# First graph layer: edge attributes loaded into the message slot, node rows added onto them by the gather

**Profile.** The page is one execution under the profiler, slowest core; times in us unless marked ns, Lnnn a source line. Parts: engine busy times, 40 slices in busy tenths (PEclk is TensorE's granted clock), DMA queues, the critical chain, the costliest instruction groups (busy, mean ns, idle before and its releaser), DMA issues.

```text
span 4164.8 us, 43057 instructions
## 1 busy us (share of the span) xinstructions
PE 2018.6 (48%) x11769; PEld 1877.6 (45%) x11770; DVE 1139.8 (27%) x2293; ACT 579.4 (14%) x729; POOL 3151.5 (76%) x3133
## 2 busy tenths in 40 slices
PE   1323233333323332333466665766666666566666
PEld 1323233223323332333365665765656666565565
DVE  2212122222212221222233333333333233333333
ACT  0101011011101110111111111211111121111111
POOL 6777777777777777777577777777777777777776
PEclk9555555555655555565556665566666666666565
DMA  8222222222222222222111111111111111111111
GB/s 140 60 51 60 51 60 60 53 58 60 60 54 59 60 60 51 60 60 60 30 29 32 28 32 30 30 32 32 28 32 32 28 32 32 32 28 32 31 32 26
DMA packets 275090, 188.97 MB, mean 45 GB/s; under 512 B 186961, under 2 KB 197713, under 8 KB 275077
## 3 DMA queue, kind: packets, MB, share of 16 engines
q0 software_dynamic: 100032, 102.63, 13.1%
q1 hardware_dynamic: 134848, 58.67, 5.8%
q10 hardware_dynamic: 40197, 27.53, 2.7%
HBM read 169.17 MB, written 12.87 MB: 44 GB/s over the span
## 4 chain that ended last, share of the span: by engine, by line
POOL 73%; issue 23%; ACTq 1%; DMA 1%; POOLq 1%; PE 0%; DVE 0%; DVEq 0%; ACT 0%
POOL gat L343 73%; ACTq L380 1%; DMA sum<-zeros 1%; POOLq L253 0%; PE z_ps L485 0%; PE sum_ps L478 0%; POOLq L349 0%; PE wide_ps L507 0%; DMA gat<-in_x,idx 0%; DVE x_b L664 0%; DMA gat<-A_dram,idx 0%; DMA B_dram<-AB_b 0%; DVE stats L651 0%; ACT msg L399 0%; DVE hT L685 0%
## 5 line engine op out<-in xcount | busy, mean ns | idle before, releaser
L343 POOL DMA_INDIRECT gat<-A_dram,idx x1563 | 1605.2, 1027 | 505.4 <-issue 505.4
L343 POOL DMA_INDIRECT gat<-in_x,idx x1563 | 1545.3, 989 | 486.6 <-issue 475.7
L478 PE MATMUL sum_ps<-hot,msg 128*64 128x96 f32 (+1 forms) x6272 | 989.1, 344 | 1424.5 <-ACT msg L399 1424.0
L478 PEld LDWEIGHTS sum_ps<-hot,msg 128*64 128x64 f32 (+1 forms) x6272 | 905.5, 211 | 1479.6 <-ACT msg L399 1256.2
L536 PE MATMUL z_ps<-B_win,attr 96*128 96x64 f32 x3136 | 579.8, 365 | 28.3 <-ACT attr L438 28.3
L536 PEld LDWEIGHTS z_ps<-B_win,attr 96*128 96x128 f32 x3136 | 575.1, 283 | 39.8 <-issue 38.8
L399 ACT ACTIVATE msg<-gat 128x512 f32<-128x512 f32 x392 | 245.4, 629 | 2280.7 <-DVE gat L674 1337.1
L526 PE MATMUL wide_ps<-ident,hot 128*96 128x128 f32 x1568 | 330.0, 386 | 440.9 <-DVE hot L622 440.9
L526 PEld LDWEIGHTS wide_ps<-ident,hot 128*96 128x96 f32 x1568 | 258.3, 179 | 488.9 <-DVE hot L622 337.5
L674 DVE TENSOR_TENSOR gat<-gat,attr 128x512 f32<-128x512 f32 x196 | 138.1, 705 | 1179.1 <-DMA gat<-in_x,idx 1179.1
L622 DVE TENSOR_TENSOR hot<-dst_rel,window 128x768 f32<-128x768 f32 x392 | 372.8, 951 | 97.1 <-issue 74.6
(11 more groups left out here) (64 smaller groups left out, 439.0 us busy)
## 6 DMA issues: line engine op xcount, KB each, us to landing
attr<-in_ea SPq DMA_DIRECT2D x196, 256.0 KB
gat<-in_x,idx POOLq DMA_INDIRECT x1563
gat<-A_dram,idx POOLq DMA_INDIRECT x1563
idx<-in_src SPq DMA_DIRECT2D x392, 4.0 KB
B_win<-B_dram SPq DMA_DIRECT2D x196, 24.0 KB, 1.7
sum<-zeros ACTq DMA_DIRECT2D x1, 3209.4 KB
sum<-zeros ACTq DMA_DIRECT2D x1, 3160.0 KB
x_b<-in_x ACTq DMA_DIRECT2D x14, 224.0 KB, 3.0
```

The source lines that it names most:

```text
L343: pool.indirect_dma_start(out=gat[:, u, j * D:(j + 1) * D], out_offset=None, in_=table[:, :], in_offset=bass.IndirectOffsetOnAxis(ap=idx[: ...
L478: mm = pe.matmul(sum_ps[u % 2][0:rows, 0:WIN], msg[:, u, j, 0:rows], hot[:, u, j, :], start=(j == 0), stop=(j == TILES - 1))
```

**Old kernel.**

| what | value |
|---|---|
| time, median of 3 runs | 4175.12 us (4166.1 to 4180.32) |
| span of the profiled execution | 4164.8 us |
| PE busy | 2018.6 us (48%) |
| DVE busy | 1139.8 us (27%) |
| ACT busy | 579.4 us (14%) |
| POOL busy | 3151.5 us (76%) |
| DMA engines, mean busy, 500 to 1000 us / 2500 to 3000 us | 0.25 / 0.16 |
| software DMA queue (the gathers) | 102.63 MB, 13.1% of 16 engines' span |

**Computes.**

```python
def _L0_gnn_ref(x, edge_index, edge_attr, W, b, eps):
    src = edge_index[0]
    dst = edge_index[1]
    msg = jax.nn.relu(x[src] + edge_attr)
    agg = jax.ops.segment_sum(msg, dst, num_segments=x.shape[0])
    h = (1.0 + eps) * x + agg
    out = h @ W.T + b
    return jax.nn.relu(out)

def _L1_gnn_ref(h, e, src, dst, W1, b1, W2, b2):
    x = jnp.concatenate([h[src], h[dst], e], axis=1)
    m = jax.nn.relu(x @ W1 + b1) @ W2 + b2
    return jax.ops.segment_sum(m, dst, num_segments=h.shape[0])

x = _layernorm(x + _L0_gnn_ref(x, edge_index, edge_attr_64, L0_gnn_W, L0_gnn_b, L0_gnn_eps), axis=-1)
x = _layernorm(x + _L1_gnn_ref(x, edge_weight1, src, dst, L1_gnn_W1, L1_gnn_b1, L1_gnn_W2, L1_gnn_b2), axis=-1)
```

**Change tried.** In the first layer the attributes are loaded straight into `gat` once the slot's last relu is done; the gather waits for that load instead of for the relu, and its transfers carry `compute_op=ALU.add`, so that the node row is added onto the attributes in the transfer. VectorE's addition is left out, and the relu waits for the gathers. The second layer's gathers keep the plain form. In the second layer the relu's wait moves, and the wait in `spread_B` counts that layer's own additions.

```diff
@@ sync, load_groups0
-                        sp.wait_ge(added[u], m)
+                        sp.wait_ge(msg_made[u], m)
                         sp.dma_start(idx[:, u, :], src_v(t, u)).then_inc(idx_in[u], 16)
-                        sp.dma_start(attr[:, u, :], ea_v(t, u)).then_inc(attr_in[u], 16)
+                        sp.dma_start(gat[:, u, :], ea_v(t, u)).then_inc(attr_in[u], 16)
...
-                sp.wait_ge(added[u], n_pass * TURNS + 1)
+                sp.wait_ge(msg_made[u], n_pass * TURNS + 1)
@@ gpsimd
-            def gather_group(table, m, u, tiles):
+            def gather_group(table, m, u, tiles, onto_attr):
 
                 pool.wait_ge(idx_in[u], m * 16)
-                pool.wait_ge(msg_made[u], m)
+                if onto_attr:
+
+                    pool.wait_ge(attr_in[u], m * 16)
+                else:
+                    pool.wait_ge(msg_made[u], m)
                 carry_wait(pool)
                 for j in range(tiles):
 
                     pool.indirect_dma_start(
                         out=gat[:, u, j * D:(j + 1) * D], out_offset=None, in_=table[:, :],
                         in_offset=bass.IndirectOffsetOnAxis(ap=idx[:, u, j:j + 1], axis=0),
+                        compute_op=ALU.add if onto_attr else ALU.bypass,
                     ).then_inc(gathered[u], 16 if j + 1 < tiles else 16 * (TILES + 1 - tiles))
...
-            gather_pass(x, 0)
+            gather_pass(x, 0, True)
...
-                gather_pass(A_dram, k + n_pass)
+                gather_pass(A_dram, k + n_pass, False)
@@ scalar
             def relu(m, u):
 
-                act.wait_ge(added[u], m + 1)
                 act.wait_ge(seg_done[u], m)
...
             def turn0(k, t, m, own):
                 for u in range(RING):
+                    act.wait_ge(gathered[u], m * (16 * TILES))
                     relu(m, u)
...
                     if u + 1 < RING:
                         copy_turned(own, u + 1)
+                    act.wait_ge(added[u], own + 1)
                     relu(m, u)
@@ tensor, spread_B
-                v, c = last_user(u, m)
+                v, c = last_user(u, own)
                 pe.wait_ge(added[v], c)
@@ vector, turn0
                 for u in range(RING):
-                    dve.wait_ge(gathered[u], m * (16 * TILES))
-                    dve.wait_ge(attr_in[u], m * 16)
-                    dve.tensor_tensor(gat[:, u, :], gat[:, u, :], attr[:, u, :], ALU.add).then_inc(added[u], 1)
                     if u + 1 < RING:
                         make_hot(t, m, u + 1)
```

More of the change, by code:

```diff
@@ L345, in gather_group, with gather_pass @@
                         in_offset=bass.IndirectOffsetOnAxis(ap=idx[:, u, j:j + 1], axis=0),
+                        compute_op=ALU.add if onto_attr else ALU.bypass,
                     ).then_inc(gathered[u], 16 if j + 1 < tiles else 16 * (TILES + 1 - tiles))
-            def gather_pass(table, k):
+            def gather_pass(table, k, onto_attr):
                 with pool.Fori(0, TURNS - 1) as t:
                     for u in range(RING):
-                        gather_group(table, turn_no(pool, k, t), u, TILES)
+                        gather_group(table, turn_no(pool, k, t), u, TILES, onto_attr)
                 m = turn_no(pool, k, TURNS - 1)
                 for u in range(RING - 1):
-                    gather_group(table, m, u, TILES)
-                gather_group(table, m, RING - 1, LAST_TILES)
-            gather_pass(x, 0)
+                    gather_group(table, m, u, TILES, onto_attr)
+                gather_group(table, m, RING - 1, LAST_TILES, onto_attr)
+            gather_pass(x, 0, True)
             n_pass = passes(pool)
@@ L362, in _ @@
                 with pool.Fori(1, n_pass) as k:
-                    gather_pass(x, k)
+                    gather_pass(x, k, True)
                 carry_wait(pool)
```

**Outcome.** New time over old: 1.2219, so slower.

The changed kernel took 5097.32 us (median of 4 runs, 5094.39 to 5101.69), the kernel before 4170.61 us beside it: ratio 1.2219, 95% interval 1.2197 to 1.2241. It is 22% slower, 927 us in the medians and 929.8 us in the spans of the two profiled executions (5094.6 - 4164.8).

A forecast was written before the change was run, and what follows sets the result against it. The prediction took GpSimd, which issues the row gathers, to bound the first layer. Removing VectorE's addition counted close to 0 us and the adding gathers 295 us: 4175 + 295 = 4470 us, range 4165 to 4850 us.

The forecast's parts named there:

- What sets the pace: First layer: GpSimd, issuing 1563 row gathers at about 1.25 us each, bounds the kernel; VectorE and transfers have almost none.
- The surcharge: First layer's adding gathers: reading each row's destination too adds 189 ns, 40% of a 472 ns bound; 295 us in all.
- The rival: First layer's gathers: POOL's time is independent of the transfer's work; time stays about 4175 us; within 0.3% given 0.36.
- Where a still slower time would come from: First layer's gathers: a time slower still would come from transfers no longer keeping pace with POOL; no size given.
- The attribute load: First layer: load waits for the activation, POOL for the load; hidden by seven slots except a few us at start.
- VectorE's addition worth nothing: First layer: removing the addition at L674, 196 times 705 ns, 138 us busy, is worth close to 0 us.

**Why the prediction was wrong.**

**What made the outcome.** An adding gather holds GpSimd for 1575 ns on average where a plain one takes 989 ns, and GpSimd sets the pace of the first layer. 1563 times 586 ns is 916 us, of 930 us by which the profiled spans differ. With the gathers set back to the plain form and the rest of the change kept, the kernel took 4131 us; with the adding form alone put into the kernel before, 5070 us.

**What sets the pace: right.** The prediction said that GpSimd's gathers set the end and that the transfers and VectorE do not. The chain of waits put 73% on POOL and 23% on its issue gaps before, 79% and 20% after. That a longer gather makes the kernel slower came from this.

**The surcharge: the step that failed.** The prediction took an extra read of each row's destination as the cause, bounded its cost by half of 944 ns, 472 ns, if all of the time went by accesses to rows, and put in 189 ns for each gather, 295 us in all. Measured were 586 ns in the means, above the bound itself, 916 us in all. The sum put a part that doesn't go by rows at nothing, and that part is most of it. With every gather cut to 32 rows, the plain gather of the second layer still took 867 ns against 955 with 128 rows, so little of its time goes by rows; and of the surcharge of 590 ns between the medians of the same kernel 475 ns remained at 32 rows. Adding is mostly a dearer instruction, not dearer rows. So slower was the right direction, but for a cause, the accesses to rows, with which only some 115 of the 590 ns went when three quarters of the rows did. A bound worked out from rows of the plain form had no ground for a form that no row showed, and the range, up to 4850 us, took the bound for safe. The rival, that GpSimd's time doesn't depend on what the transfer does with a row, failed as well: 1545 against 944 ns for the same rows. It said that the DMA engines are busy for a fifth of this stage at most; they were busy for 0.25 of it from 500 to 1000 us, which leaves room all the same.

**Where a still slower time would come from: wrong.** The prediction named transfers that no longer keep pace. With a quarter of each row's bytes the adding gather stayed at a median of 1545 ns and the kernel at 5099 us. With 32 rows a gather, so 48 packets in place of 144 and a quarter of the bytes, it still took 1342 ns. So the pace of the transfers isn't what makes it long. The Trainium skill, "DMA: Bandwidth & Descriptors", section "SWDGE vs HWDGE vs iDMA", says that for such transfers a core of GpSimd computes the descriptors in software; the trace agrees in so far as issuing a gather occupies POOL for 955 or 1545 ns. The Trainium skill, "DMA: Bandwidth & Descriptors", section "Anatomy of one DMA — SWDGE (gpsimd) path", calls descriptor generation a small, variable part of a transfer's fixed cost. How much of the 1545 ns is descriptor generation is not shown, but the whole issue is not small here: it paces a layer, and the measurement decides.

**The attribute load: right.** The prediction expected its new wait to be hidden by the seven slots but for a few us at the start. POOL waited for the load once, 4.2 us.

**VectorE's addition worth nothing: not quite.** The prediction held that GpSimd gathers on beside VectorE's addition without a longer instruction. With the gathers put back to the plain form, the rest of the change made the kernel 1% faster, 4131 against 4172 us (ratio 0.9881 to 0.9914). The prediction was right that the addition isn't on the chain, but it looked at one gather beside an addition. The one-hot build that follows that addition, and the next gather (start us, duration us), stand right behind it in the trace of the kernel before:

```profile
1008.36 0.94 DVE L622 TENSOR_TENSOR hot<-dst_rel,window 128x768 f32<-128x768 f32 x1
...
1008.96 1.16 POOL L343 DMA_INDIRECT gat<-in_x,idx  x1 [0.30 <-issue]
```

The gather began while the one-hot build had 0.34 us to run, and took 1.16 in place of 0.94 us. Over the first layer before, 257 gathers began while the addition or a one-hot build was running, and were 0.27 us over the median on average. Their 68.7 us are nearly all of the 69.9 us by which the layer's gathers exceed the median in sum. The 77 gathers during which such an instruction began only later were not longer (0.1 ns on average). Without the addition 84 plain gathers began so, and the whole excess was 34.8 us, which is the gain of 35 us in POOL's busy time. In these traces a lengthened gather was longer by what VectorE's instruction still had to run, less 0.13 us (median). The 61 of the 257 that were not lengthened either found less than 0.14 us left or had begun within 0.06 us of VectorE's instruction.

It isn't simply less work beside POOL, though: with the adding form, keeping the addition gave 5070 us and dropping it 5097 us, and the excess was 18.5 against 47.0 us. With the addition kept, 109 gathers were lengthened (by over 0.02 us), by 0.16 us on average; without it 118 were, by 0.38 us, as more of VectorE's instruction was left when they began. What counts is how much of VectorE's instruction is left when a gather begins; that was read from the traces and not isolated by a run. The Trainium skill, "SBUF — State Buffer", section "Who interferes with whom", says that a VectorE instruction with two inputs in SBUF contends with a GpSimd instruction that reads SBUF. Both of these VectorE instructions are such, a gather reads its indices from SBUF, and the traces agree, with the 0.27 us above. It adds, as an inference, that such an instruction doesn't stall the generation of descriptors; the traces show that the gather is held, and not which part of its work.

**Open.** Why the adding form has so large a fixed part is not shown. It goes along with a change from 32 to 144 packets for each gather, but with 48 packets it still took 475 ns more, so the number of packets alone doesn't explain it.

**What to carry to other kernels.**

Where GpSimd's indirect transfers pace a stage, count first what each instruction costs on GpSimd: an addition of 705 ns for eight gathers on a mostly idle VectorE was cheaper than about 590 ns for every one of the eight on the pacing engine. Before pricing a form of instruction that no row shows, don't share out the known form's time over its rows; vary the rows or the bytes, and see how much is fixed. VectorE work off the chain can still lengthen the gathers that begin while it runs, here for a per cent of the time.

**What the runs showed of the hardware.**

- An indirect transfer that adds cost GpSimd 1545 ns for 128 rows, 1412 for 64 and 1342 for 32; the plain form 955, 914 and 867 (medians of one stretch). Rows of 64 and of 256 bytes cost the same.
- The adding form moved each row in a packet of its own, with 16 small packets more: 144, 80 and 48 packets for 128, 64 and 32 rows, against 32 in the plain form at each of these sizes.
- A gather that began over 0.06 us after VectorE's addition or one-hot build, and while that still ran, was longer by what was left of it, less 0.13 us; one during which VectorE's instruction began later wasn't longer.
- For the same bytes the first layer's gathers kept each DMA engine busy for 273 us in the plain form and 595 us in the adding form, in packets of 2048 and of 256 bytes. The engines had room for it; GpSimd, which issues the gathers, had not.
